# Attention's factor as a tangent of a logarithm, in place of an exponential of one

**Profiler page.** How to read it: one execution, slowest core, us unless ns; L and a number is a source line. 1 busy time by engine, 2 the same in 40 slices (tenths; PEclk the granted TensorE clock), 3 DMA queues, 4 the chain that set the end, 5 groups by cost and what they waited for, 6 DMA issues and landing times.

```text
span 473.9 us, 5105 instructions; the slowest of 8 cores (469.8 to 473.9 us)
## 1 busy us (share of the span) xinstructions
PE 433.3 (91%) x1476; PEld 263.3 (56%) x1476; DVE 289.3 (61%) x710; ACT 393.7 (83%) x594; POOL 83.0 (18%) x106
## 2 busy tenths in 40 slices
PE   5789999899999999899999999999998999778990
PEld 3335665466645565466554665456654665457790
DVE  3826559555677359664695557674595647632757
ACT  2379998999989999899989999899989999565240
POOL 0200112012210212002130212101120022009302
PEclk9879999999999999999999999999999999899996
DMA  7000002000100002000010002000010000230000
GB/s 201 37 1 2 0 0 68 0 0 1 68 0 1 0 0 68 1 0 1 15 52 1 1 0 68 1 0 1 1 66 2 0 0 1 78 133 1 1 1 22
DMA packets 3914, 10.62 MB, mean 22 GB/s; under 512 B 816, under 2 KB 1712, under 8 KB 3888
## 3 DMA queue, kind: packets, MB, share of 16 engines
q1 hardware_dynamic: 3312, 9.83, 6.6%
q10 hardware_dynamic: 576, 0.46, 0.5%
HBM read 10.03 MB, written 0.26 MB: 22 GB/s over the span
## 4 chain that ended last, share of the span: by engine, by line
PE 69%; ACT 15%; DVE 7%; issue 5%; DMA 2%; POOLq 0%; POOL 0%; SPq 0%; ACTq 0%; DVEq 0%
PE bank L754 19%; PE bank L703 8%; PE bank L679 7%; PE bank L681 7%; PE bank L680 7%; PE bank L788 5%; ACT Q L523 3%; ACT y L533 3%; PE bank L772 2%; DMA x<-x_dram 2%; ACT L582 2%; PE bank L773 2%; PE bank L902 2%; ACT Q L528 1%; PE bank L737 1%
## 5 line engine op out<-in xcount | busy, mean ns | idle before, releaser
L754 PE MATMUL bank<-hid,wraw 128*128 128x512 f32 (+1 forms) x240 | 110.8, 578 | 0.1
L1051 DVE SCALAR_TENSOR_TENSOR x<-bank,par,y 128x512 f32<-128x512 f32 (+1 forms) x60 | 44.0, 733 | 74.7 <-ACT y L562 73.8
L541 ACT ACTIVATE hid<-bank,par 128x512 f32<-128x512 f32 (+1 forms) x120 | 74.8, 679 | 1.2 <-PE bank L681 0.9
L679 PE MATMUL bank<-x_h,wf_h 128*128 128x512 f32 (+1 forms) x120 | 61.2, 510 | 1.0 <-issue 1.0
L754 PEld LDWEIGHTS bank<-hid,wraw 128*128 128x128 f32 x240 | 44.9, 189 | 29.4 <-issue 22.1
L1028 DVE SCALAR_TENSOR_TENSOR y<-x,par,y 128x512 f32<-128x512 f32 x33 | 24.7, 749 | 40.3 <-ACT y L533 23.2
L703 PE MATMUL bank<-x,wraw 128*128 128x512 f32 x92 | 44.5, 625 | 4.9 <-DVE Q L971 4.3
L584 ACT ACT_TABLE_LOAD x37 | 47.5, 1283 | 0.7
L582 ACT ACT_TABLE_LOAD x37 | 47.5, 1283 | 0.7
L681 PE MATMUL bank<-x_h,wf_l 128*128 128x512 f32 (+1 forms) x120 | 46.3, 385 | 0.0
L680 PE MATMUL bank<-x_l,wf_h 128*128 128x512 f32 (+1 forms) x120 | 46.0, 384 | 0.0
(11 more groups left out here) (210 smaller groups left out, 817.1 us busy)
## 6 DMA issues: line engine op xcount, KB each, us to landing
wraw<-w_dram SPq DMA_DIRECT2D x7, 768.0 KB, 4.3
x<-x_dram SPq DMA_DIRECT2D x3, 256.0 KB, 9.5
wraw<-w_dram SPq DMA_DIRECT2D x1, 576.0 KB, 9.7
x<-w_dram SPq DMA_DIRECT2D x1, 512.0 KB, 4.9
x<-row_dram SPq DMA_DIRECT2D x1, 512.0 KB, 6.7
bias_rows<-bias_dram SPq DMA_DIRECT2D x1, 512.0 KB, 8.3
w<-w_dram SPq DMA_DIRECT2D x1, 512.0 KB, 9.2
x<-x_dram ACTq DMA_DIRECT2D x1, 256.0 KB, 5.4
```

The lines of the kernel that those rows point to most:

```text
L541: nc.scalar.activation(hid[:, block_cols(l, c, j)], bank_of("H", l, c, j)[:, 0:size(l)], GELU, bias=param(l, BF1 + j)).then_inc(hid_done, 1)
L679: nc.tensor.matmul(bank, w_h, a_h, start=True, stop=False)
L754: nc.tensor.matmul(bank, raw(l, WF2 + j * P, P), hid[:, h], start=(j == 0), stop=(j == FB - 1)).then_inc(wf2_mm, 1)
L1051: nc.vector.scalar_tensor_tensor(out=(x1, x)[w][:, cols(l, c)], in0=bank_of(f"C{w + 1}", l, c)[:, 0:size(l)], scalar=param(l, (S1, S2)[w]) ...
```

**Starting point.**

| | us |
|---|---|
| median of 3 runs | 476.17 (475.52 to 491.13) |
| the profiled execution, slowest core | span 473.9 |
| spans of the 8 cores | 469.8 to 473.9 |
| granted TensorE clock, mean per core | 0.977 to 0.985 |

**Computes.**

```python
Q = jax.nn.elu(q) + 1.0
K = jax.nn.elu(k) + 1.0
KV = jnp.einsum('nsh,nsh->nh', K, v)
Ksum = jnp.sum(K, axis=1)
Z = 1.0 / (Q * Ksum[:, None, :] + EPS_Z)      # EPS_Z = 1e-6
V = Q * KV[:, None, :] * Z
attn = jax.nn.gelu(jnp.einsum('nla,ad->nld', V, Wo) + bo)
x = _layernorm(attn + residual, ln1_s, ln1_b)
residual = x
h = jax.nn.gelu(jnp.einsum('nld,df->nlf', x, Wf1) + bf1)
ff = jax.nn.gelu(jnp.einsum('nlf,fd->nld', h, Wf2) + bf2)
x = _layernorm(ff + residual, ln2_s, ln2_b)
```

**Change tried.** With u = ln Q + ln(Ksum/eps), the factor is (1 + tanh(u/2))/2. ScalarE's two passes a chunk become ln Q (`lq`), which doesn't need the sums, and a tangent (`th`) with scale 0.5 and half of ln(Ksum/eps) as its bias, in the table set of the gelus. New are a one-column logarithm (`lc`) and GpSimd's halving (`hl`). Floors keep both logarithms finite. The orders of the steps of a round and the banks are new on every engine; the count of table loads in a round stays five of each set.

```diff
 ROUND_TENSOR = """
-    Q:3 X1:0 X1:1 mv wo:0 wo:1 wo:2 C1:0 C1:1 S1:0 C1:2 moved S1:1 S1:2 wo:3 H:0:0 H:0:1 H:0:2 H:0:3
-    H:1:0 H:1:1 F:0:0 F:0:1 C1:3 F:0:2 F:0:3 H:1:2 H:1:3 F:1:0 S1:3 F:1:1 H:2:0 C2:0 F:1:2 F:1:3 H:2:1
-    H:2:2 H:2:3 F:2:0 S2:0 C2:1 H:3:0 H:3:1 F:2:1 F:2:2 F:2:3 H:3:2 H:3:3 K:0 S2:1 F:3:0 F:3:1 C2:2 Q:0
-    F:3:2 F:3:3 X2:3 V:0 S2:2 C2:3 K:1 Q:1 S2:3 V:1 K:2 Q:2 K:3 V:2 V:3
+    Q:3 X1:0 moved X1:1 mv wo:0 wo:1 wo:2 C1:0 S1:0 C1:1 C1:2 S1:1 S1:2 H:0:0 H:0:1 H:0:2 H:0:3 H:1:0
+    H:1:1 wo:3 F:0:0 H:1:2 F:0:1 F:0:2 F:0:3 C1:3 H:1:3 F:1:0 F:1:1 S1:3 F:1:2 H:2:0 F:1:3 H:2:1 C2:0
+    H:2:2 H:2:3 H:3:0 S2:0 C2:1 H:3:1 F:2:0 F:2:1 H:3:2 F:2:2 F:2:3 H:3:3 Q:0 S2:1 K:0 F:3:0 C2:2 F:3:1
+    F:3:2 F:3:3 V:0 X2:3 K:1 C2:3 S2:2 Q:1 S2:3 V:1 Q:2 K:2 K:3 V:2 V:3
 """
 LAST_TENSOR = """
     X1:0 X1:1 mv wo:0 wo:1 C1:0 S1:0 C1:1 S1:1 H:0:0 H:0:1 H:0:2 H:0:3 F:0:0 H:1:0 F:0:1 H:1:1 F:0:2 H:1:2 F:0:3
     F:1:0 H:1:3 F:1:1 turn_w1 X2:0 C2:0 F:1:2 F:1:3 S2:0 X2:1 C2:1 S2:1 gram_of_w1
 """
 ROUND_SCALAR = """
-    eq:3 ln:0 ez:0 ln:1 ln:2 ez:1 ez:2 gelu_set ga:0 ga:1 ga:2 sq1:0 exp_set lv1:0 sq1:1 rt1:0 sq1:2
-    ln:3 ez:3 lv1:1 rt1:1 lv1:2 rt1:2 gelu_set ga:3 gh:0:0 gh:0:1 gh:0:2 gh:0:3 gh:1:0 sq1:3 sh1:3
-    gh:1:1 gf:0 gh:1:2 gh:1:3 exp_set lv1:3 rt1:3 gelu_set gh:2:0 gf:1 sq2:0 gh:2:1 gh:2:2 gh:2:3
-    exp_set lv2:0 sq2:1 rt2:0 gelu_set gh:3:0 gh:3:1 gf:2 gh:3:2 gh:3:3 exp_set lv2:1 ek:0 rt2:1 sq2:2
-    eq:0 gelu_set gf:3 exp_set lv2:2 sq2:3 rt2:2 ek:1 eq:1 lv2:3 rt2:3 ek:2 eq:2 rk:3 ek:3
+    lq:2 eq:3 lc gelu_set th:0 th:1 th:2 ga:0 ga:1 ga:2 sq1:0 exp_set lv1:0 rt1:0 sq1:1 sq1:2 lq:3 lv1:1
+    rt1:1 lv1:2 rt1:2 gelu_set th:3 gh:0:0 gh:0:1 gh:0:2 ga:3 gh:0:3 gh:1:0 gh:1:1 gh:1:2 gf:0 sq1:3 sh1:3
+    gh:1:3 exp_set lv1:3 rt1:3 gelu_set gf:1 gh:2:0 gh:2:1 sq2:0 gh:2:2 gh:2:3 exp_set lv2:0 rt2:0
+    gelu_set gh:3:0 sq2:1 gh:3:1 gh:3:2 gf:2 gh:3:3 exp_set ek:0 lv2:1 eq:0 rt2:1 sq2:2 gelu_set gf:3
+    exp_set ek:1 sq2:3 lv2:2 rt2:2 eq:1 lv2:3 rt2:3 eq:2 ek:2 lq:0 ek:3 rk:3 lq:1
 """
 LAST_SCALAR = """
-    ln:0 ln:1 ez:0 ez:1 gelu_set ga:0 ga:1 sq1:0 exp_set lv1:0 sq1:1 rt1:0 lv1:1 rt1:1 gelu_set gh:0:0
+    lc gelu_set th:0 th:1 ga:0 ga:1 sq1:0 exp_set lv1:0 sq1:1 rt1:0 lv1:1 rt1:1 gelu_set gh:0:0
     gh:0:1 gh:0:2 gh:0:3 gh:1:0 gh:1:1 gh:1:2 gf:0 gh:1:3 turned_w1:0 turned_w1:1 sq2:0 gf:1 exp_set
     lv2:0 sq2:1 rt2:0 lv2:1 rt2:1
 """
 ROUND_VECTOR = """
-    c wos mq:3 bv sy1:2 mkq:3 hy1:2 ly1:2 pq:3 n1:0 h1:0 l1:0 n1:1 h1:1 l1:1 n1:2 h1:2 sy1:3 ly1:3 sl1:3
-    l1:2 sy2:0 hy2:0 n1:3 sy2:1 h1:3 hy2:1 ly2:1 l1:3 n2:0 sl2:1 h2:0 l2:0 sy2:2 ly2:2 n2:1 mk:0 h2:1
-    sh2:2 sl2:2 mq:0 mkq:0 l2:1 mkk:0 set_moved kv:0 n2:2 mk:1 mq:1 mkq:1 n2:3 mkk:1 mk:2 kv:1 mkk:2
-    mkk:3 mq:2 ks kse mkq:2 kv:2 kv:3
+    c wos mq:3 bv mkq:3 sy1:2 hy1:2 ly1:2 pq:3 n1:0 h1:0 l1:0 n1:1 h1:1 l1:1 n1:2 h1:2 sy1:3 l1:2 ly1:3
+    sy2:0 sl1:3 hy2:0 n1:3 h1:3 l1:3 sy2:1 hy2:1 ly2:1 n2:0 h2:0 set_moved l2:0 sl2:1 sy2:2 ly2:2 mk:0
+    mkk:0 mq:0 n2:1 h2:1 sh2:2 l2:1 sl2:2 kv:0 mk:1 mkq:0 mkk:1 n2:2 mq:1 kv:1 n2:3 mkq:1 mq:2 mk:2 mkq:2
+    mkk:2 mkk:3 ks kse kv:2 kv:3
 """
 LAST_VECTOR = """
     c wos bv n1:0 h1:0 l1:0 n1:1 h1:1 l1:1 mean_of_w1 n2:0 l2:0 n2:1 l2:1
 """
 ROUND_POOL = """
-    wqkv_high hy1:3 ly2:0 wqkv_low sh2:1 wf1_high hy2:2 pq:0 wf1_low pq:1 pq:2
+    hy1:3 wqkv_high ly2:0 wf1_high wqkv_low sh2:1 wf1_low hy2:2 pq:0 pq:1 pq:2 hl
 """
 LAST_POOL = ""
 
 FIRST_TENSOR = "K:0 V:0 K:1 V:1 K:2 V:2 Q:0 K:3 V:3 Q:1 Q:2"
-FIRST_SCALAR = "ek:0 ek:1 ek:2 eq:0 ek:3 rk:3 eq:1 eq:2"
+FIRST_SCALAR = "ek:0 ek:1 ek:2 eq:0 ek:3 rk:3 eq:1 lq:0 eq:2 lq:1"
 FIRST_VECTOR = "mk:0 mkk:0 kv:0 mk:1 mkk:1 mk:2 kv:1 mkk:2 mq:0 kv:2 mkq:0 mq:1 mkk:3 mkq:1 ks kse kv:3 mq:2 mkq:2"
-FIRST_POOL = "pq:0 pq:1 pq:2"
+FIRST_POOL = "pq:0 pq:1 pq:2 hl"
 
 
 
 ROUND_TILES = {
...
+    "Q:3": ("V:1", 1), "C1:0": ("C2:3", 1), "moved": ("Q:1", 1), "C1:1": ("Q:2", 1), "mv": ("K:3", 1),
...
 }
 
-FIRST_BANKS = ("C2:3", "K:1", "V:1", "K:3", "K:2", "Q:2", "V:2", "V:3")
+FIRST_BANKS = ("V:1", "C2:3", "Q:1", "Q:2", "K:3", "K:2", "V:2", "V:3")
 LAST_TILES = {
     "C1:0": (3, None), "C1:1": (5, None),
     "mv": (0, None), "wo:0": (1, None), "wo:1": (2, None), "S1:0": (4, None),
...
@@ -517,21 +522,28 @@
                                      bias=bias_of("Q", l, c)).then_inc(expq_done, 1)
 
 
-            def ln_z(l, c):
-                act.wait_ge(Q_done[0 if l == LAST else c], l + 1)
+            def ln_q(l, c):
+                act.wait_ge(Q_done[c], l + 1)
+                nc.scalar.activation(Q[:, whole(c)], Q[:, whole(c)], ACT.Ln).then_inc(ln_q_done, 1)
+
+            def ln_ratio(l):
+
                 act.wait_ge(sums_step, SUM_STEPS * l + 2)
-                nc.scalar.activation(Q[:, cols(l, c)], Q[:, cols(l, c)], ACT.Ln, bias=1.0,
-                                     scale=ks_eps).then_inc(ln_z_done, 1)
-
-            def exp_z(l, c):
-                act.wait_ge(ln_z_done, upto(l, c))
-                nc.scalar.activation(Q[:, cols(l, c)], Q[:, cols(l, c)], ACT.Exp, scale=-1.0).then_inc(z_done, 1)
+                after(act, half_set, l)
+                nc.scalar.activation(ln_ks, ks_eps, ACT.Ln).then_inc(ln_ratio_done, 1)
+
+            def tanh_attend(l, c):
+
+                act.wait_ge(ln_q_done, upto(l, 0 if l == LAST else c))
+                act.wait_ge(half_set, l + 1)
+                nc.scalar.activation(Q[:, cols(l, c)], Q[:, cols(l, c)], ACT.Tanh, bias=half_ln,
+                                     scale=0.5).then_inc(tanh_done, 1)
 
             def gelu_attend(l, c):
                 act.wait_ge(wo_mm, upto(l, c))
                 act.wait_ge(attn_bias_set, l + 1)
                 nc.scalar.activation(y[:, cols(l, c)], bank_of("wo", l, c)[:, 0:size(l)], GELU, bias=attn_bias[:, :],
-                                     scale=-1.0).then_inc(gelu_done[0], 1)
+                                     scale=0.5).then_inc(gelu_done[0], 1)
 
             def gelu_hidden(l, c, j):
                 act.wait_ge(wf1_mm, upto_block(l, c, j))
@@ -595,10 +607,14 @@
                     high_square(int(name[2]) - 1, r, *at)
                 elif name in ("h1", "h2"):
                     high(int(name[1]) - 1, r, *at)
-                elif name == "ln":
-                    ln_z(r, *at)
-                elif name == "ez":
-                    exp_z(r, *at)
+                elif name == "lq":
+                    l = r + (at[0] < LN_BEFORE)
+                    if l < LAST or at[0] == 0:
+                        ln_q(l, *at)
+                elif name == "lc":
+                    ln_ratio(r)
+                elif name == "th":
+                    tanh_attend(r, *at)
                 elif name == "ga":
                     gelu_attend(r, *at)
                 elif name == "gh":
@@ -733,7 +749,7 @@
             def attend_out(l, c):
                 free_bank(pe, "wo", l, c)
                 pe.wait_ge(wo_c_set, l + 1)
-                pe.wait_ge(z_done, upto(l, c))
+                pe.wait_ge(tanh_done, upto(l, c))
                 nc.tensor.matmul(bank_of("wo", l, c)[:, 0:size(l)], wo_c[:, :], Q[:, cols(l, c)], start=True,
                                  stop=True).then_inc(wo_mm, 1)
 
@@ -984,7 +1000,8 @@
 
             def make_q(l, c):
                 dve.wait_ge(elu_done, upto(l, c))
-                nc.vector.tensor_scalar(Q[:, whole(c)], Q[:, whole(c)], 1.0, None, ALU.add).then_inc(Q_done[c], 1)
+                nc.vector.tensor_scalar(Q[:, whole(c)], Q[:, whole(c)], 1.0, Q_FLOOR, ALU.add,
+                                        ALU.max).then_inc(Q_done[c], 1)
 
 
 
@@ -992,13 +1009,13 @@
                 dve.wait_ge(K_done, upto(l, CHUNKS - 1))
                 if l > 0:
 
-                    dve.wait_ge(ln_z_done, upto(l - 1, CHUNKS - 1))
+                    dve.wait_ge(ln_ratio_done, l)
                 nc.vector.tensor_reduce(ks, ksp[:, :], AX.X, ALU.add).then_inc(sums_step, 1)
 
             def scale_sum(l):
                 first = SUM_STEPS * l
                 dve.wait_ge(sums_step, first + 1)
-                nc.vector.tensor_scalar(ks_eps, ks, 1.0 / EPS_Z, None, ALU.mult).then_inc(sums_step, 1)
+                nc.vector.tensor_scalar(ks_eps, ks, 1.0 / EPS_Z, RATIO_FLOOR, ALU.mult, ALU.max).then_inc(sums_step, 1)
                 nc.vector.tensor_scalar(ks_guard, ks, TINY, None, ALU.max).then_inc(sums_step, 1)
                 dve.wait_ge(sums_step, first + 3)
                 nc.vector.reciprocal(ks_rec, ks_guard).then_inc(sums_step, 1)
@@ -1015,7 +1032,7 @@
 
             def bias_attention(l):
                 dve.wait_ge(bias_mm, l + 1)
-                nc.vector.tensor_scalar(attn_bias[:, :], bank_of("mv", l)[:, 0:1], param(l, BO), None,
+                nc.vector.tensor_scalar(attn_bias[:, :], bank_of("mv", l)[:, 0:1], 0.5, param(l, BO), ALU.mult,
                                         ALU.add).then_inc(attn_bias_set, 1)
 
             def add_residual(w, l, c):
@@ -1435,8 +1452,15 @@
 
             def make_q(l, c):
```

(23 more changed lines are left out.)

**Outcome.** Run time went up by 3.2%.

The changed kernel is slower: 1.032 times the time of the kernel before (95% interval 1.029 to 1.035), that is about 15 us more: 488.99 to 492.38 us against 475.52 and 476.17 us. Three more runs of the kernel before (490.61 to 491.14 us) and one of the changed kernel (503.54 us, two of its cores at a mean clock of 0.92) were in a slower state of the chip and are left out of this comparison. The profiled execution took 492.37 us, its slowest core 490.6 us, the others 483.4 to 488.7 us.

What follows compares the result with a forecast made beforehand. Each layer was taken as bound by TensorE's gapless chain and, in the 14.0 us turn, by ScalarE. Net 1.9 us a layer, 15 us over eight turns, less a quarter, gave 11 us: predicted 465 us, range 459 to 473.

Steps and rivals of the forecast that it cites:

- 11 us in eight turns: Whole gain forecast: net 1.9 us a layer, 15 us over eight turns, less a quarter lost in new waits.
- The first block product starts about 2.8 us earlier: End of the turn: the feed-forward part's first product was to start about 2.8 us earlier after the projections.
- Its three parts: In the turn: earlier gelu 1.65 us, chunk 0's root before chunk 1's square 0.5, "moved" ahead of mv about 0.5.
- The first part: ScalarE's shorter queue after the projections: first attention gelu near 194.9 instead of 196.57, 1.65 us earlier.
- If TensorE stays full: Condition on the net 1.9 us a layer: TensorE has no gaps in the stretch behind the turn.
- the moved product: wo:3, 0.86 us directly ahead of the first block product, was to move into the full stretch behind it.
- The allowance for new waits: A quarter of the 15 us expected lost in new waits (banks, sums of K 0.7 us later), leaving 11 us.
- The step that was named: Sums of K, expected 0.7 us later because Q:2's elu stands ahead of them.
- The prediction's way to a slower result: ln Q:0 ahead of K:3's passes, late sums and new bank order: over 3 us new waits a layer, about 484 us.

**Why the prediction was wrong.**

The forecast was 465 us, faster by about 11 us; the kernel became about 15 us slower (ratio 1.032). The main cause is one instruction: GpSimd's pass over Q, changed from multiply and add to add and maximum, took 2.0 us instead of 0.62 to 0.76, and with the old form alone 1.37 of the 2.21 us lost in a layer came back. The second cause is the new orders of steps with their banks: with the old algebra in them a layer took 1.93 us more than before, and the new algebra gave only 1.17 us of that back. The lengths of one layer at full clock:

| kernel | turn | stretch | layer |
|---|---|---|---|
| before | 14.0 | 40.7 | 54.72 |
| changed | 13.9 | 43.0 | 56.93 |
| changed, cheap GpSimd pass | 12.6 | 43.0 | 55.56 |
| changed, GpSimd's old order | 13.9 | 42.5 | 56.38 |
| changed, both of these | 12.5 | 43.0 | 55.48 |
| old algebra in the new orders, both of these | 13.2 | 43.4 | 56.65 |
| new algebra in nearly the old orders, both of these | 13.8 | 42.4 | 56.16 |

(The turn runs from the end of the projections to the first product of the feed-forward part, the stretch from there to the end of the next projections.) The turn barely gained and the stretch grew by 2.3 us. Against the forecast rather than against the kernel before, the orders weigh more: 11 us in eight turns are 1.4 us a layer, so a layer of 53.3 us was expected; of the 3.6 us missing, 1.45 came back with both repairs on GpSimd, and 2.1 us stayed.

1. **The pass over Q on GpSimd was left out of the sum. This is the main cause.** The diff changes it from multiply by 1 and add 1 to add 1 and maximum with 2^-62, and the prediction took ln of Q:2 as ready, at no cost. The pass took 1.99 us in the mean instead of 0.76, ScalarE waited 12.5 us for it in the run, and VectorE's passes beside it grew (the last one for the sum over K from 0.69 to 1.01 us). With the old form of that one instruction, and the floor as a bias of the logarithm, a layer fell from 56.93 to 55.56 us. Put alone into the kernel before, the new form cost 6.6 us of the whole time, 5.4 us on the four cores with the higher clock.
2. **"The first block product starts about 2.8 us earlier": mis-sized.** Its three parts (1.65, 0.5 and 0.5 us) add up to 2.65. Measured, the product started 0.1 us earlier as changed, and 1.5 us with the cheap pass and GpSimd's old order. The first part was nearly right: there the first attention gelu came 4.13 us after the projections instead of 5.58, 1.45 us earlier where 1.65 were forecast. But then each of the three gelus had to follow its Wo product, 0.86 us each, and the first square came only 0.8 us earlier. Of the 1.5 us, 0.86 are merely the product wo:3 that moved out of the turn.
3. **"If TensorE stays full": it didn't, and this is the second cause.** The stretch was to grow by the moved product, 0.86 us, to 41.6 us; it took 43.0 us. TensorE stood idle for 0.93 us of it, 0.91 us in one wait for a VectorE subtraction that ran beside one of GpSimd; the other 0.5 us are longer busy time of its products, and why they took longer is open. With that collision and the slow pass both undone the stretch was still 43.0 us, and 43.4 us with the old algebra. In these two kernels the chain of waits lay for 18 us ahead of the projections on ScalarE, with four table loads of 1.28 us, and on VectorE, where it had been on TensorE throughout; TensorE's waits were 0.7 to 0.95 us. The amount of ScalarE's work doesn't explain it: with the old algebra it was busy 38.9 of 43.4 us (38.0 of 40.7 before); only with the new algebra is it also nearly full, 41.0 of 43.0 us. The cost lies in the order of what waits for what; which of the moved steps or banks does it wasn't isolated.
4. **The allowance for new waits, a quarter of the gain, had no row behind it.** The step that was named, the sums over K, did come later (0.2 us after the projections' end instead of 0.3 ahead of it, partly through GpSimd's slow pass), but the losses lay elsewhere.
5. GpSimd's new order was not looked at: its subtraction beside VectorE's cost TensorE a wait of 0.9 us a layer. Undone alone it gave 0.55 us back, on top of the cheap pass 0.08.
6. The prediction's way to a slower result, with a chance of 0.06, was new waits of over 3 us a layer from ln Q:0 ahead of K:3's passes, the late sums and the bank order, and 484 us. New waits from the orders there were, but the sums came only 0.5 us later, no run shows the share of the other two, and GpSimd's price for the floor wasn't in it.

In the new orders, with both repairs, the new algebra saved 1.17 us a layer against the old one, and those orders cost 1.93 us. In nearly the old orders its layer was 1.44 us longer than before, so a gain of its own is shown in the new orders only. No tested kernel was shorter than the kernel before at full clock.

**What to carry to other kernels.**

When a change adds a second operation to an instruction "for free" (a floor, a clamp), price that instruction anew on its own engine, above all on GpSimd, and ask who waits for it once its result is needed earlier. When the chain lies on one full engine, a reordering can't only be judged by the place where it helps: look at the longest stretch without a wait, and ask for every moved step whose table load or buffer it now stands behind. Measure algebra and order apart; here one gained 1.17 and the other lost 1.93 us a layer.

**What the runs showed of the hardware.**

- On GpSimd, a 128x512 fp32 pass of multiply and add by constants took 0.62 us where nothing held it, and one of add and maximum 2.03 us in the median (22 passes each, with the shortest at 1.92 us), in the old order as in the new. On VectorE a pass of add alone and one of add and maximum both took 0.42 us. The Trainium skill (GPSIMD Engine Reference, section "Engine selection") calls elementwise work with one input "roughly line-rate" on GpSimd. For multiply and add the trace is near that, with 0.62 us beside VectorE's 0.42 us; for add and maximum it differs, and the measurement decides.
- A subtraction of two tensors on VectorE took 0.69 us alone and 1.77 us beside a GpSimd subtraction of 1.29 us.
- TensorE's clock fell to its lower level in the turn of the kernel with the new algebra in nearly the old orders. There TensorE waited 0.5 us for the sums and 1.1 us for the tangent. Windows of 2 us on core 2 (busy us, and the granted clock near the end of the line):

```profile
140.00:142.00 2.00, 0.77 (x4) 0.30 (x2) 1.45 (x7) 1.97 (x4) 0.66 (x2) 1.00 0.00 0
142.00:144.00 2.00, 1.60 (x3) 0.81 (x4) 0.00 (x0) 1.48 (x3) 0.00 (x0) 0.72 0.00 0
144.00:146.00 2.00, 2.00 (x3) 0.79 (x3) 0.00 (x0) 0.96 (x2) 0.00 (x0) 0.50 0.00 0
```

The clock of 0.50 is 1.2 GHz. The three Wo products took 4.51 us there and 2.81 us in a turn of the same kernel at clock 1.00. Such a layer took 57.8 us, one of the same kernel without the fall 56.16 us, so the fall cost 1.7 us a layer. Whether it falls differs from layer to layer with the same waits; on core 7 two layers kept the clock and the next ones didn't. In the changed kernel one wait of 1.3 us in the turn, for the tangent, left the clock at 1.00.
